# Macaron block (FFN, attention, FFN): layer norm steps and the down-projection's token tiles moved in both FFNs

### Which function is being tuned?

```
def ffn(x):                      # B=4, S=4096, D=1024, hidden 4096
    h = bit_linear(x, w1)        # per-token int8 quantization, ternary weights
    h = silu(depthwise_conv1d(h, conv_w, conv_b))      # 3 taps along the sequence
    return bit_linear(h, w2)
x = x + 0.5 * ffn(layernorm(x))
x = x + attention(layernorm(x))  # 16 heads, relative position bias
x = x + 0.5 * ffn(layernorm(x))
```

### Which lines change?

- The layer norms of the next group's tiles start at steps 0, 2, 20 and 22. Two run interleaved, so xin, the statistics and their semaphores are doubled; x is loaded two tiles ahead, issued at steps 11, 11, 28 and 30.
- Token tile k of the down-projection runs k steps behind tile 0; where a bank starts a new half, its matmuls are the step's last. The evictions are one in a step, in four steps.
- There are two residual buffers instead of four: the load of residual tile u+2 follows the store of tile u.
- A second xin lies at the start of the large buffer, which moves the rest of it by 1024 columns; some startup work waits for one more ternary weight block.

```diff
+        o_x = take(D)
...
-        o_yq, o_xr, o_s2 = take(NC * 256), take(4 * 512), take(512)
+        o_yq, o_xr, o_s2 = take(NC * 256), take(2 * 512), take(512)
...
-        xres = [big[:, o_xr + 512 * i:o_xr + 512 * (i + 1)] for i in range(4)]
+        xres = [big[:, o_xr + 512 * i:o_xr + 512 * (i + 1)] for i in range(2)]
...
-        xin = ph.sb("xin", [128, D], F32)
+        xin = [big[:, o_x:o_x + D], ph.sb("xin", [128, D], F32)[:, :]]
...
         def xtile(i):
 
             if startup and i < 5:
                 return xfirst[:, D * i:D * (i + 1)]
-            return xin[:, :]
+            return xin[i % 2]
...
-        xild = ph.sem("xild")
+        xild = ph.sems("xild", 2)
...
-        xrl, xsv = ph.sems("xrl", 4), ph.sems("xsv", 4)
+        xrl, xsv = ph.sems("xrl", 2), ph.sems("xsv", 2)
...
-            return xfd[i] if i < len(xfd) else xild
+            return xfd[i] if i < len(xfd) else xild[i % 2]
+
+        def lnt(name, i):
+
+            w = {"bn6": 12, "mv": 2}.get(name, 1)
+            return sm[name][:, w * (i % 2):w * (i % 2) + w]
 
         def rows_of(i):
...
             g, ct = divmod(n, 32)
             out = []
             if g + 1 < NG:
-                for j in range(4):
-                    i, s = 4 * (g + 1) + j + 1, ct - 7 * j
+                for j, at in enumerate((0, 2, 20, 22)):
+                    i, s = 4 * (g + 1) + j + 1, ct - at
                     if 0 <= s < 9 and (i >= pre or s >= 7):
                         out.append((i, s))
...
-        LASTN = NS + A + 34
+        LASTN = NS + A + 37
...
                 def load_x(i):
-                    if i > pre and not (startup and i < 5):
-                        sync.wait_ge(q16d.h, q16d.at(i - pre))
+                    if startup and i == 6:
+                        sync.wait_ge(ternd.h, ternd.at(NC + 1))
+                    if i >= base + 2:
+                        sync.wait_ge(q16d.h, q16d.at(i - pre - 1))
...
 
-                def load_res(g, h, k):
-                    m = 8 * g + 4 * h + k
-                    if m >= 4:
-                        sync.wait_ge(xsv[k].h, xsv[k].at(16 * (m // 4)))
+                def load_res(u):
+                    g, h, k = u // 8, u // 4 % 2, u % 4
+                    if u >= 2:
+                        sync.wait_ge(xsv[u % 2].h, xsv[u % 2].at(16 * (u // 2)))
                     t = 512 * g + 128 * k
-                    sync.dma_start(out=xres[k], in_=xsrc[t:t + 128, 512 * h:512 * (h + 1)]
-                                   ).then_inc(xrl[k].h, xrl[k].up(16))
-
-                def store_res(g, h):
-                    for k in range(4):
-                        t = 512 * g + 128 * k
-                        sync.wait_ge(xod.h, xod.at(8 * g + 4 * h + k + 1))
-                        sync.dma_start(out=xdst[t:t + 128, 512 * h:512 * (h + 1)],
-                                       in_=xres[k]).then_inc(xsv[k].h, xsv[k].up(16))
+                    sync.dma_start(out=xres[u % 2], in_=xsrc[t:t + 128, 512 * h:512 * (h + 1)]
+                                   ).then_inc(xrl[u % 2].h, xrl[u % 2].up(16))
+
+                def store_res(u):
+                    g, h, k = u // 8, u // 4 % 2, u % 4
+                    t = 512 * g + 128 * k
+                    sync.wait_ge(xod.h, xod.at(u + 1))
+                    sync.dma_start(out=xdst[t:t + 128, 512 * h:512 * (h + 1)],
+                                   in_=xres[u % 2]).then_inc(xsv[u % 2].h, xsv[u % 2].up(16))
 
...
                         if g + 1 < PG:
                             load_u(g + 1)
-                        else:
+                        elif g + 1 == max(PG, 1):
                             load_x(4 * g + 5)
-                    for i, s in ln_at(n):
-                        if s == 6 and i >= pre and i < 4 * (g + 2):
-                            load_x(i + 1)
+                            load_x(4 * g + 6)
                     tg, o = tail(n)
-                    if o == 10 and 0 <= tg < NG:
-                        if startup and tg == 0:
+                    if o == 10 and tg == 0:
+                        if startup:
                             sync.wait_ge(ternd.h, ternd.at(2 * NC))
-                        for k in range(4):
-                            load_res(tg, 0, k)
-                    if o == A + 17 and 0 <= tg < NG:
-                        store_res(tg, 0)
-                        for k in range(4):
-                            load_res(tg, 1, k)
-                    if o == A + 1 and 0 <= tg - 1 < NG:
-                        store_res(tg - 1, 1)
+                        load_res(0)
+                        load_res(1)
+                    for xg, h, at in ((tg, 0, A + 17), (tg - 1, 1, A + 1)):
+                        if 0 <= o - at < 4 and 0 <= xg < NG:
+                            u = 8 * xg + 4 * h + o - at
+                            store_res(u)
+                            if u + 2 < 8 * NG:
+                                load_res(u + 2)
+                    for j, at in enumerate((11, 11, 28, 30)):
+                        i = 4 * (g + 1) + j + 1
+                        if ct == at and g + 1 < NG and i >= pre and i + 2 < NT:
+                            load_x(i + 2)
                 for s in xsv:
                     sync.wait_ge(s.h, s.n)
 
...
-                                       landed(i).at(16 if i < base else 16 * (i - base + 1)))
+                                       landed(i).at(16 if i < base else
+                                                    16 * ((i - base) // 2 + 1)))
...
-                        if i > pre:
-                            vector.wait_ge(xcd.h, xcd.at(i - pre))
-                            vector.wait_ge(rsd.h, rsd.at(i - pre))
-                        vector.bn_aggr(sm["mv"][:r], sm["bn6"][:r, :12]
+                        if i > pre + 1:
+                            vector.wait_ge(xcd.h, xcd.at(i - pre - 1))
+                            vector.wait_ge(rsd.h, rsd.at(i - pre - 1))
...
                     for xg, h, at in ((tg, 0, A + 16), (tg - 1, 1, A)):
-                        if o == at and 0 <= xg < NG:
-                            vector.wait_ge(mm2d.h, mm2d.at(32 * xg + 16 * (h + 1)))
-                            for k in range(4):
-                                m = 8 * xg + 4 * h + k
-                                vector.wait_ge(xrl[k].h, xrl[k].at(16 * (m // 4 + 1)))
-                                c = 4 * (xg % 2) + k
-                                vector.scalar_tensor_tensor(
-                                    xres[k], psA[:, 512 * k:512 * (k + 1)],
-                                    sm["e2"][:, c:c + 1], xres[k], AL.mult, AL.add
-                                ).then_inc(xod.h, xod.up())
+                        if 0 <= o - at < 4 and 0 <= xg < NG:
+                            k = o - at
+                            u = 8 * xg + 4 * h + k
+                            vector.wait_ge(mm2d.h, mm2d.at(32 * xg + 16 * (h + 1) + k))
+                            vector.wait_ge(xrl[u % 2].h, xrl[u % 2].at(16 * (u // 2 + 1)))
+                            c = 4 * (xg % 2) + k
+                            vector.scalar_tensor_tensor(
+                                xres[u % 2], psA[:, 512 * k:512 * (k + 1)],
+                                sm["e2"][:, c:c + 1], xres[u % 2], AL.mult, AL.add
+                            ).then_inc(xod.h, xod.up())
...
 
-                def mm2_chunk(g, q):
-
-                    h, p = divmod(q, 16)
-                    for k in range(4):
+                def mm2_step(n):
+
+                    ins = None
+                    ks = [k for k in range(4) if 0 <= n - 32 - A - k < NS]
+                    ks.sort(key=lambda k: (n - 32 - A - k) % 16 == 0)
+                    for k in ks:
                         ps = psA[:, 512 * k:512 * (k + 1)]
+                        at = n - 32 - A - k
+                        g, q = divmod(at, 32)
+                        h, p = divmod(q, 16)
+                        if k == 0 and q < 16:
+                            tensor.wait_ge(rqd.h, rqd.at(16 * g + q + 1))
                         if p == 0:
                             if 2 * g + h >= 1:
                                 tensor.wait_ge(xod.h, xod.at(4 * (2 * g + h - 1) + k + 1))
@@ -659,7 +677,8 @@
                                 ps, yq[:, 512 * c + 128 * k:512 * c + 128 * (k + 1)],
                                 T2[:, 1024 * c + 512 * h:1024 * c + 512 * (h + 1)],
                                 start=False, stop=(c == NC - 1))
-                    ins.then_inc(mm2d.h, mm2d.up())
+                    if ins is not None:
+                        ins.then_inc(mm2d.h, mm2d.up())
 
                 def up_proj(n):
                     g, c = divmod(n, 32)
@@ -736,11 +755,7 @@
                             if i >= pre:
                                 ln_transpose(i)
                             e1_broadcast(i)
-                    for dg, q in ((tg, o - A), (tg - 1, o + 32 - A)):
```

(58 more changed lines are left out.)

### What does the profiler show before the change?

One profiled execution on the slowest core, in us unless ns is written; L12 is line 12 of the kernel. 1 busy time (PEld: TensorE's weight loads), 2 busy tenths in 40 slices (PEclk: granted clock), 3 DMA queues, 4 the chain that ended last, 5 costly groups with the idle time before them and its releaser, 6 DMA issues. The chain is left out here.

```text
span 3199.8 us, 55797 instructions; the slowest of 8 cores (3190.7 to 3199.8 us)
## 1 busy us (share of the span) xinstructions
PE 2818.6 (88%) x14456; PEld 1331.4 (42%) x14456; DVE 2221.9 (69%) x3415; ACT 2307.9 (72%) x3131; POOL 783.2 (24%) x911
## 2 busy tenths in 40 slices
PE   0466999999997996799989999999999997899998
PEld 0143444344342442344434444444444444443443
DVE  7889999998997882232135556666665656999893
ACT  2898776766765661434579999999999994767672
POOL 1123443533533210000021111111111111454220
PEclk9989999999998998899999999999999998999999
DMA  7700112211211123633244433333333432001101
GB/s 243 213 21 27 47 40 68 53 41 40 64 50 40 27 54 96 207 102 97 66 111 132 124 100 99 92 102 97 102 93 94 105 91 77 28 34 42 59 27 66
DMA packets 135516, 261.45 MB, mean 82 GB/s; under 512 B 29096, under 2 KB 63016, under 8 KB 135210
## 3 DMA queue, kind: packets, MB, share of 16 engines
q1 hardware_dynamic: 134054, 257.66, 28.5%
q10 hardware_dynamic: 1156, 0.22, 0.0%
HBM read 202.65 MB, written 55.17 MB: 81 GB/s over the span
## 5 line engine op out<-in xcount | busy, mean ns | idle before, releaser
L1733 ACT ACTIVATE p3et<-p3sc 128x820 bf16<-128x820 f32 (+1 forms) x1056 | 817.8, 884 | 25.2 <-DVE p3sc L1580 16.6
L1639 PE MATMUL p3av<-p3et,p3vx 128*128 128x410 bf16 (+1 forms) x2560 | 654.9, 337 | 34.3 <-DVE p3avs L1469 33.9
L1625 PE MATMUL p3sc<-p3qd,p3kd 128*128 128x410 bf16 (+1 forms) x2560 | 651.4, 335 | 15.2 <-DMA p3qd<-qscr 10.5
L658 PE MATMUL f1psA<-T,f1big 128*128 128x512 fp8e4 x2048 | 489.4, 381 | 12.9 <-ACT f1big L869 9.8
L860 ACT ACTIVATE f1cv<-f1H,cbsb,cwsb 128x512 f32<-128x512 f32 x256 | 207.8, 812 | 240.7 <-DVE f1H L547 231.1
L1580 DVE TENSOR_TENSOR p3sc<-p3sc,p3strip 128x410 f32<-128x410 f32 (+17 forms) x432 | 201.9, 467 | 248.2 <-PE p3sc L1625 237.4
L935 POOL COPY f1small<-f1H 128x2 f32<-128x2 f32 x224 | 235.3, 1051 | 520.5 <-DVE f1H L547 418.4
L1765 POOL COPY p3vx<-V 128x2048 bf16<-128x2048 bf16 x80 | 151.6, 1896 | 792.9 <-PE p3av L1639 792.7
L1639 PEld LDWEIGHTS p3av<-p3et,p3vx 128*128 128x128 bf16 x2560 | 240.4, 97 | 250.1 <-issue 67.2
L1625 PEld LDWEIGHTS p3sc<-p3qd,p3kd 128*128 128x128 bf16 x2560 | 216.5, 97 | 280.0 <-issue 168.7
L658 PEld LDWEIGHTS f1psA<-T,f1big 128*128 128x128 f16 x2048 | 190.0, 97 | 266.6 <-issue 62.8
(11 more groups left out here) (200 smaller groups left out, 4176.0 us busy)
## 6 DMA issues: line engine op xcount, KB each, us to landing
p3kd<-kscr SPq DMA_DIRECT2D x160, 256.0 KB, 4.0
f1big<-w SPq DMA_DIRECT2D x64, 512.0 KB, 7.0
p3strip<-sscr SPq DMA_DIRECT2D x64, 359.0 KB, 4.5
f1big<-x SPq DMA_DIRECT2D x64, 256.0 KB, 4.7
x1s<-f1big SPq DMA_DIRECT2D x64, 256.0 KB, 4.6
p2in<-x1s SPq DMA_DIRECT2D x32, 512.0 KB, 4.6
f1xin<-x SPq DMA_DIRECT2D x27, 512.0 KB
kscr<-p2st SPq DMA_DIRECT2D x64, 128.0 KB, 2.7
```

The source lines that it names most:

```text
L658: ins = tensor.matmul(ps, yq[:, 512 * c + 128 * k:512 * c + 128 * (k + 1)], T2[:, 1024 * c + 512 * h:1024 * c + 512 * (h + 1)], start=Fals ...
L1625: ins = tensor.matmul(sc[n % 3][:, 512 * i:512 * i + qw], kd[s][:, c:c + 128], qd[s][i][:, 0:qw], start=True, stop=True)
L1639: ins = tensor.matmul(av[:, 0:qw], vx[b % 2][:, 128 * kt:128 * (kt + 1)], et[n % 4][:, QW * i:QW * i + qw], start=(t == 0 and i == 0), sto ...
L1733: scalar.activation(dst, src, AF.Exp).then_inc(expd.h, expd.up())
```

### How long did it take before?

| | |
|---|---|
| Time, median of 3 (us) | 3205.34 (3200.69 to 3594.23) |
| Profiled execution, time (us) | 3201.57 |
| Its span, slowest core (us) | 3199.8 (cores 3190.7 to 3199.8) |
| PE busy | 2818.6 us, 88% |
| ACT busy | 2307.9 us, 72% |
| DVE busy | 2221.9 us, 69% |
| POOL busy | 783.2 us, 24% |
| Granted TensorE clock, core 6 | 0.973 of full speed |

### What was predicted before the run?

The prediction took TensorE to bound the kernel where the change acts, with VectorE nearly as busy in places. From 3205 us it took 20 and 10 off and added 22, giving 3197 us, range 3178 to 3214 us.

### What happened to the run time?

Run time went down by 0.75%.

| | before | after |
|---|---|---|
| Lowest of 20 runs (us) | 3200.69 | 3181.57 |
| Median of 20 runs (us) | 3234.4 | 3185.33 |
| Profiled execution's slowest span (us) | 3199.8 | 3183.7 |
| Ratio after / before, 95% interval | | 0.9925 [0.9902, 0.9949] |

The ratio says 0.75% faster, 16 to 31 us, within 2%. The two profiled spans differ by 16 us.

The account below looks back on a forecast made before the run.

Parts of the forecast that it names:

- A long load at 1000 us in the first FFN: VectorE waits 17.96 us for the 127-row xin load; two xin buffers start it 38 us ahead: 20 us off.
- Moving one layer norm out of the crowded steps: VectorE work of about 3.5 us leaves steps 0 to 20: 1.5 us in each of 7 groups, 10 us off.
- Two residual buffers cost 22 us in the drains: Bank k+2 waits for store, then load; this just fits in full steps, but the drains of two FFNs lose 22 us.
- 6 us once between two halves: In each FFN's drain, steps last about 1.7 us and the fourth bank is due after 5.2 us: 6 us lost.
- 5 us at the end: In each FFN, the last store leaves about 11 us after the first eviction, formerly after 2.72 us of evictions: 5 us lost.
- The estimate of 3.6 us for each transfer: SyncE does store, then load, at 3.6 us each, so the fourth bank is ready 11 us after the first eviction.
- The sum, 3197 us: Forecast time of the whole kernel, 3205 - 20 - 10 + 22 us; chance of within 2% 0.97.
- The strongest way to the other side: Store-load chains also stall VectorE by 1.5 us in each of 22 full-step halves: 3228 us; chance of slower 0.02.

### Why was the prediction right, and which of its terms were mis-sized?

The main cause of the outcome is two gains that outweigh one loss. In the loops of the FFNs 39.9 us went: 22 us were one x load that TensorE had waited for, and 18 us were steps in which VectorE bound the group. In the drains 24 us net were lost, because residual loads now wait for stores.

**A long load at 1000 us in the first FFN costs 20 us, and two xin buffers take it away.** Right. With nothing but that load of 127 rows split into 112 and 15, the old kernel's first FFN loop fell from 894.5 to 872.6 us and its time by the ratio 0.9929 [0.9914, 0.9944]. The new kernel with only its layer norms back at steps 0, 7, 14 and 21 has the same loop, 872.2 us. In the new kernel the load is as slow (21 to 28 GB/s in the 20 us from 940 us), but it is issued 46 us before its use, where 38 were forecast. The windows of the old kernel give it away: from 1000 to 1010 us no engine is busy at all, while the DMA share is 0.06 at 26 GB/s. A share of 0.06 is one engine of 16; a load of 128 rows and 512 KB landed in 3.6 us in the kernel with the split. By the Trainium skill, "DMA: Bandwidth & Descriptors", section "Why a DMA increments its semaphore by 16 and not by 1", the number of engines that a DMA uses is the largest one up to 16 that divides the slowest dimension of both sides, and for 127 partitions it is 1. The trace agrees, with 0.06 of 16 engines and 22 us from issue to landing. The cost was more than the wait itself (18 us): the granted clock was 0.57, 0.50 and 0.73 in the slices of the stall and behind it, where it is 1.00 on either side, so the work resumed at the 1.2 GHz level.

**Moving one layer norm out of the crowded steps saves 1.5 us a group, 10 us in all.** Right mechanism, the term too small: 17.5 us. With the layer norms alone put back at steps 0, 7, 14 and 21, the new kernel's loops grew by 15.2 and 2.3 us. The prediction counted one layer norm leaving steps 0 to 20 and took the later steps as nearly full. The stretch that binds runs from one set of evictions to the next, steps 6 to 22: there VectorE was busy 66.39 of 68.10 us and TensorE idle for 5.3. 5.4 us of VectorE's work left it, about one and a half layer norms at the forecast's 3.5 us each, and it takes 61.3 us. The other stretch held VectorE for 52.52 of 59.30 us, so it had 6.8 us of room, and it grew by 2.7 us only. The share of a whole group (92 to 94% of VectorE) hid a full half and a slack one.

**Two residual buffers cost 22 us in the drains and nothing in full steps.** Right in mechanism and near in total: the drains grew by 10.6 and 13.8 us, 24 together. In full steps VectorE never waited for a residual; all of the first FFN's six waits (18.2 us) lie in the drain. When the last residual tiles of the new kernel get buffers of their own, the drains are 76.8 us each, so the chain costs 13.5 and 15.2 us, and 4 us of gain stand against it: the tiles a step apart end with one eviction in place of four (drains 79.7 and 78.2 to 76.7 and 76.8 us in the old kernel with only that changed). That the total came so near is partly luck, as its parts were off and made up for each other. Forecast were, in each FFN, 6 us once between two halves and 5 us at the end. Measured (medians over the cores), the last four evictions took 10.6 and 10.8 us from first to last end for 2.7, so 8 us were lost there. Between halves 1 to 3 us were lost, but twice in the first FFN's drain (32.7 and 32.7 us from half to half for 32.0 and 30.5) and in the second's (32.8 and 33.8 for 30.4 and 30.4): the second half of the last group but one is evicted in the drain too. The estimate of 3.6 us for each transfer was high for the first store (2.1 us to the next issue) and near for the second (3.5 us); the fourth bank's eviction began 9.7 us after the first's, where 11 were forecast.

**The sum, 3197 us.** Measured 3185.33; the sum was 12 us too high. The term that was most off is that of the layer norms' steps. The terms came out as 22 for 20, 17.5 for 10 and 24 for 22 us, which is 7.5 of the 12. Some 2 us more are the starting point: 3205 us was a median of three runs, and 11 of the 15 runs of the old kernel beside the experiments lie from 3201.89 to 3205.21 us, with a median of 3203.1. The last 2 us are not assigned to a cause: attention, which the change does not touch, varies by 8 us between cores, and the two profiled spans differ by 16 us, at the edge of the 16 to 31 us that the ratio's interval allows. The strongest way to the other side, VectorE stalled in each of 22 full-step halves, did not happen.

### What carries over to other kernels?

Read a periodic loop in windows that follow its own phases, not as a mean: a VectorE share of 93% over a group was 97% in one half and 89% in the other, and moving work between them paid without removing any. A ring of buffers that fits the steady steps must be checked again where the steps get short, at the drain; buffers that the loop has finished with are free there, and using them was worth 27 us of span. An odd last tile deserves a look of its own: its 127 rows took 22 us, where a load of 128 rows took 3.6.

### What did the runs show of the hardware?

- One DMA of 127 rows x 4 KB took 22 us from issue to landing at a DMA share of 0.06 (26 GB/s). The same rows as 112 and 15 took 3.5 and 3.6 us.
- Stores and loads of 256 KB issued one or two at a time landed in a median of 2.5 and 3.0 us (after, the first FFN), those issued in batches of four in 4.6 and 4.7 us (before).
- Core 6 of before: around a TensorE gap that filled the 10 us from 1000 us, the granted clock was 0.57 in that slice, 0.50 in the next (the 1.2 GHz level), a mean of 0.73 in the one behind it, and 1.00 (2.4 GHz) again from 1030 us.
